# Reordering the opening of a two-layer attention and expert-choice kernel

**Profiler page.** The page is one execution under the profiler, slowest core; times in us unless marked ns, Lnnn a source line. Parts: engine busy times, 40 slices in busy tenths (PEclk is TensorE's granted clock), DMA queues, the critical chain, the costliest instruction groups (busy, mean ns, idle before and its releaser), DMA issues.

```text
span 442.0 us, 8170 instructions
## 1 busy us (share of the span) xinstructions
PE 404.9 (92%) x2666; PEld 341.4 (77%) x2666; DVE 269.7 (61%) x641; ACT 283.8 (64%) x533; POOL 193.2 (44%) x192
## 2 busy tenths in 40 slices
PE   1989978799999999999999999999999896889994
PEld 1557656678888888888888888888887784778893
DVE  3566444876676667667667667666666537883333
ACT  2255627568777777777777877777776356666430
POOL 6810212445765675676566577567565001000000
PEclk9999999999999999999999999999999995699998
DMA  8400000076000000000000000000000000000001
GB/s 232 127 1 0 3 0 1 0 196 234 1 1 1 1 0 2 2 1 1 2 2 0 0 0 1 0 0 0 1 0 2 0 1 1 1 1 0 2 0 49
DMA packets 7504, 9.63 MB, mean 22 GB/s; under 512 B 371, under 2 KB 4270, under 8 KB 7470
## 3 DMA queue, kind: packets, MB, share of 16 engines
q1 hardware_dynamic: 5646, 7.11, 5.3%
q10 hardware_dynamic: 1824, 2.10, 1.6%
HBM read 8.68 MB, written 0.52 MB: 21 GB/s over the span
## 4 chain that ended last, share of the span: by engine, by line
PE 81%; DVE 10%; issue 2%; ACT 2%; POOL 2%; DMA 1%; SPq 0%; DVEq 0%; ACTq 0%; POOLq 0%
PE pair L1424 26%; PE pair L1376 10%; PE pair L1395 7%; PE bank L1409 6%; PE bank L1414 6%; PE pair L1189 6%; PE pair L1642 1%; DMA film<-in_L_cond_film_w_dram 1%; PE bank L1189 1%; PE pair L1548 1%; PE pair L1341 1%; PE pair L1265 1%; PE pair L1587 1%; PE bank L1587 1%; DVE xn L814 1%
## 5 line engine op out<-in xcount | busy, mean ns | idle before, releaser
L1424 PE MATMUL pair<-v_s,probs_T 128*128 128x129 f32 x1024 | 128.4, 275 | 0.6 <-ACT probs_T L667 0.6
L1424 PEld LDWEIGHTS pair<-v_s,probs_T 128*128 128x128 f32 x1024 | 124.6, 191 | 4.8 <-ACT probs_T L667 0.9
L976 DVE TENSOR_REDUCE negmax<-pair 128x1 f32<-128x512 f32 x128 | 88.2, 689 | 50.2 <-PE pair L1395 49.9
L667 ACT ACTIVATE probs_T<-bank 128x512 f32<-128x512 f32 x128 | 73.1, 596 | 48.9 <-PE bank L1414 39.6
L482 POOL TENSOR_TENSOR q_s<-kq,k_s 64x512 fp32r<-64x512 f32 x29 | 37.2, 1283 | 77.8 <-DVE k_s L964 77.8
L1395 PE MATMUL pair<-k_s,q_s 128*128 128x512 f32 x128 | 59.4, 464 | 2.8 <-DVE negmax L976 2.5
L472 POOL TENSOR_TENSOR qk_rstd<-qk_ms,minus_half 128x8 f32<-128x8 f32 x32 | 53.2, 1661 | 2.6 <-POOL qk_ms L468 0.2
L1409 PE MATMUL bank<-q_s,k_s 128*128 128x512 f32 x128 | 50.9, 398 | 0.2 <-ACT probs_T L667 0.2
L1414 PE MATMUL bank<-q_shift,k_low 128*128 128x512 f32 x128 | 50.5, 395 | 0.2 <-DVE q_shift L983 0.2
L998 DVE SCALAR_TENSOR_TENSOR x_att<-pair,o_rec,x_att 128x128 f32<-128x128 f32 x128 | 38.6, 345 | 1.1
L482 POOL TENSOR_TENSOR k_low<-kq,k_s 64x512 fp32r<-64x512 f32 x29 | 36.7, 1266 | 2.2
(11 more groups left out here) (281 smaller groups left out, 691.9 us busy)
## 6 DMA issues: line engine op xcount, KB each, us to landing
fc_raw<-in_L_cond_fc2s_dram SPq DMA_DIRECT2D x1, 2048.0 KB, 14.9
x_in<-in_x_dram ACTq DMA_DIRECT2D x1, 512.0 KB, 4.3
w<-in_L_cond_mlp_w_dram SPq DMA_DIRECT2D x2, 256.0 KB, 3.5
wout<-in_L_cond_Wout_dram SPq DMA_DIRECT2D x1, 512.0 KB
b_all<-in_L_cond_b2s_dram SPq DMA_DIRECT2D x1, 512.0 KB, 11.4
out_dram<-final SPq DMA_DIRECT2D x2, 256.0 KB, 3.5
film<-in_L_cond_film_w_dram SPq DMA_DIRECT2D x2, 128.0 KB, 5.2
wq<-in_L_cond_q_w_dram SPq DMA_DIRECT2D x1, 64.0 KB, 7.3
```

Source lines behind the costliest of these rows:

```text
L667: act.activation(probs_T[:, k % 2, :], bank[2 + k % 2][:, :], ACT.Exp).then_inc(exp_done, 1)
L976: dve.tensor_reduce(negmax[:, c:c + 1], bank[0][:, :], AX, ALU.max, negate=True).then_inc(max_done, 1)
L1424: last = pe.matmul(pair4[:, c // 2, c % 2 * (D + 1):(c % 2 + 1) * (D + 1)], probs_T[:, k % 2, c * P:c * P + P], v_s[:, r % (2 * PAIRS), k, :],
```

**Timings so far.**

| | us |
|---|---|
| median of 3 runs | 447.02 (443.39 to 447.29) |
| the profiled execution's own time / its span | 443.76 / 442.0 |
| busy PE, DVE, ACT, POOL | 404.9, 269.7, 283.8, 193.2 |
| share of PE in the chain that ended last | 81% |
| busy PE in 0:5, 5:10, 10:15 | 0.00, 1.31, 4.46 |
| busy PE in 25:30, 30:35, 35:40 | 4.50, 4.26, 4.31 |
| busy PE in 60:65, 65:70, 75:80 | 3.54, 3.38, 3.65 |

**Computes.**

```python
# layer 0: x (2, 512, 128), cond (2, 128); film(x) = x * (1 + scale) + shift, with scale, shift = cond @ w + b
h = film(rmsnorm(x, norm1_w), cond, film1_w, film1_b)
Q, K, V = h @ q_w + q_b, h @ k_w + k_b, h @ v_w + v_b
x = x + softmax(Q @ K.T * D ** -0.5) @ V @ proj_w + proj_b
h = film(rmsnorm(x, norm2_w), cond, film2_w, film2_b)
x = x + gelu(h @ mlp_w1 + mlp_b1) @ mlp_w2 + mlp_b2
# layer 1: 16 heads of 64
h = layernorm(x, ln1_g, ln1_b) + silu(cond) @ W_ada.T + b_ada
q, k, v = heads(h @ Wqkv.T)
q, k = layernorm(q, qn_g, qn_b), layernorm(k, kn_g, kn_b)
x = x + heads_joined(softmax(q @ k.T / 8) @ v) @ Wout.T
gate = softmax(tok @ Wgate.T)                 # tok: the 1024 tokens
vals, idx = top_k(gate.T, 128)                # each of 8 experts takes 128 tokens
y = gelu(layernorm(tok[idx]) @ fc1s.T + b1s) @ fc2s.T + b2s
tok = tok.at[idx].add(y * vals)
```

**Change tried.** The load of `Wqkv` moves from ScalarE's queue to SyncE's, behind the weights of layer 0's first products and its broadcast biases. In the first attention VectorE makes the low half of a weight bank between the row maximum and the reciprocal. GpSimd sets only the first of three slots of the constant rows of `k_low` and `q_shift`, and SyncE's queue copies them to the other two. In the MLP stage TensorE turns the first half's norm before the projection of the second and makes one weight bank after the first four products; VectorE's and ScalarE's lists follow, the last two low halves go among the steps of the next norm, and the gate weights' turn goes behind the last up products. GpSimd takes the low halves of keys of pieces 0 and 1 from VectorE, ScalarE squares `xn` before it moves a query half, and TensorE makes 7 x 4 dummy transposes at the start.

```diff
@@ -260,7 +260,7 @@
                              "q_beside"))
-        tiles_ready, q_low_done = sem("tiles_ready"), sem("q_low_done")
+        first_slot_set, tiles_ready, q_low_done = sem("first_slot_set"), sem("tiles_ready"), sem("q_low_done")
         xaT_done, xaT_act, xaT_dve, logits_done, logits_sub, gate_exp, gate_ready = (
@@ -376,6 +376,7 @@
                   .then_inc(bcast_in, 16)
+            sp.dma_start(wqkv_raw[:, :, :], Wqkv.rearrange("(c p) d -> p c d", p=P)).then_inc(wqkv_in, 16)
             sp.dma_start(wada[:, :], W_ada).then_inc(wada_in, 16)
@@ -385,6 +386,12 @@
             sp.dma_start(wgate[:, :], Wgate).then_inc(wout_in, 16)
+
+            sp.wait_ge(first_slot_set, 2)
+            for t in (k_low, q_shift):
+                flat = t[HD:P, :, :, :].bitcast(F32).rearrange("p s h n -> p s (h n)")
+                sp.dma_start(flat[:, 1:PAIRS, :], flat[:, 0:1, :].to_broadcast([P - HD, PAIRS - 1, 2 * N]))\
+                  .then_inc(tiles_ready, 16)
@@ -445,14 +452,14 @@
             pool.wait_ge(xpb_ready, 1)
-            link(pool.memset(k_low[HD:P, :, :, :].bitcast(F32), 0.0))
-            link(pool.memset(k_low[HD:HD + NC, :, :, :].bitcast(F32), 1.0))
-            link(pool.memset(q_shift[HD:P, :, :, :].bitcast(F32), 0.0))
-            pool.memset(v_s[:, :, :, D:D + 1], 1.0).then_inc(tiles_ready, 1)
-            norm_scale(1, 0, EPS0)
-            norm_scale(1, 1, EPS0)
-
+            link(pool.memset(k_low[HD:P, 0, :, :].bitcast(F32), 0.0))
+            link(pool.memset(v_s[:, :, :, D:D + 1], 1.0))
+            pool.memset(k_low[HD:HD + NC, 0, :, :].bitcast(F32), 1.0).then_inc(first_slot_set, 1)
+            pool.wait_ge(first_slot_set, 1)
+            pool.memset(q_shift[HD:P, 0, :, :].bitcast(F32), 0.0).then_inc(first_slot_set, 1)
+            pool.wait_ge(first_slot_set, 2)
             for b in range(B):
+                norm_scale(1, b, EPS0)
                 at = slice(b * NC, b * NC + NC)
@@ -500,21 +507,27 @@
+            def low_k(p):
+
+                pool.wait_ge(highs_done, p + 1)
+                pool.wait_ge(rstd_done, {0: 2, 1: 2, 3: 5}[p])
+                pool.tensor_tensor(piece_at(k_low, p, 0, HD), kq_from(p)[0:HD, :, :],
+                                   piece_at(k_s, p, 0, HD).bitcast(F32), ALU.subtract).then_inc(lows_done, 2)
+
             piece_scale(0, 0, 0)
...
                 .then_inc(norm_in, 1)
+            low_k(0)
             norm_scale(2, 1, EPS1)
+            low_k(1)
             piece_scale(2, 2, 2)
...
             piece_scale(4, 4, 3)
-            pool.wait_ge(highs_done, 4)
-            pool.wait_ge(rstd_done, 5)
-            pool.tensor_tensor(piece_at(k_low, 3, 0, HD), kq_from(3)[0:HD, :, :],
-                               piece_at(k_s, 3, 0, HD).bitcast(F32), ALU.subtract).then_inc(lows_done, 2)
+            low_k(3)
             every_time(pool, time)
@@ -525,7 +538,6 @@
             act.dma_start(x_in[:, :, :], x.rearrange("b (c p) d -> p (b c) d", p=P)).then_inc(x_loaded, 16)
-            act.dma_start(wqkv_raw[:, :, :], Wqkv.rearrange("(c p) d -> p c d", p=P)).then_inc(wqkv_in, 16)
             act.wait_ge(x_loaded, 16)
@@ -585,7 +597,6 @@
             square(x_mid, 1)
-            copy_weights(QK_BANKS + WOUT_BANKS + 1)
@@ -595,14 +606,14 @@
                 gelu0(n)
-            for n in range(QK_BANKS + WOUT_BANKS + 2, W_BANKS):
+            for n in range(QK_BANKS + WOUT_BANKS + 1, W_BANKS):
                 copy_weights(n)
-            act.wait_ge(wT_done, W_BANKS + 1)
-            act.activation(wgate_T[:, :], bank[6][:, 0:E], ACT.Copy).then_inc(wT_copied, 1)
             act.wait_ge(norm_in, 1)
...
                 gelu0(n)
+            act.wait_ge(wT_done, W_BANKS + 1)
+            act.activation(wgate_T[:, :], bank[6][:, 0:E], ACT.Copy).then_inc(wT_copied, 1)
             act.wait_ge(norm_T, 5)
@@ -635,6 +646,8 @@
                     wait(act, lows_done, 4 if isinstance(p, int) and p == 3 else 2 * p)
+                if isinstance(p, int) and p in (2, 3):
+                    act.wait_ge(q_low_done, p - 1)
                 act.activation(kq_from(p).rearrange("p h n -> p (h n)"), turn_bank(p)[:, :], ACT.Identity,
@@ -653,8 +666,8 @@
-                if isinstance(p, int) and p == 3:
-                    act.wait_ge(q_low_done, 1)
+                if isinstance(p, int) and p in (0, 1, 3):
+                    act.wait_ge(q_low_done, min(p + 1, 3))
                 else:
@@ -691,16 +704,16 @@
-            act.wait_ge(tiles_ready, 1)
+            act.wait_ge(tiles_ready, 32)
             for p in range(2):
...
             piece_affine(0)
+            act.wait_ge(norm_in, 2)
+            square(xn, 1)
             q_high(0, 0)
             piece_affine(1)
-            act.wait_ge(norm_in, 2)
-            square(xn, 1)
             k_high_beside(0, 0)
@@ -890,14 +903,14 @@
                        .then_inc(max0_done, 1)
+                if 2 <= g <= QK_BANKS + 1:
+                    weights_low(g - 2)
                 if g:
...
                        .then_inc(p0_ready, 1)
-                if 2 <= g <= QK_BANKS + 1:
-                    weights_low(g - 2)
                 if g == 2:
@@ -907,16 +920,14 @@
             sum_squares(1, 0)
+            scaled(1, 0, x_mid)
             attended0(1)
-            scaled(1, 0, x_mid)
             batch_out0(1)
...
             sum_squares(1, 1)
+            scaled(1, 1, x_mid)
             weights_low(QK_BANKS + WOUT_BANKS + 1)
-            scaled(1, 1, x_mid)
             into_h(1)
-            for n in range(QK_BANKS + WOUT_BANKS + 2, W_BANKS):
-                weights_low(n)
@@ -938,7 +949,9 @@
                .then_inc(norm_in, 1)
+            weights_low(QK_BANKS + WOUT_BANKS + 2)
             sum_squares(2, 0)
+            weights_low(QK_BANKS + WOUT_BANKS + 3)
             scaled(2, 0, xn)
@@ -979,7 +992,7 @@
                 if isinstance(u, int) and u == 0:
-                    dve.wait_ge(tiles_ready, 1)
+                    dve.wait_ge(tiles_ready, 32)
                 dve.tensor_tensor(q_shift[HD:HD + NC, r // 2 % PAIRS, r % 2, :].rearrange("p (c n) -> p c n", c=NC),
@@ -1026,13 +1039,11 @@
             piece_high(0, 0)
-            low_here(0, HD, q_s).then_inc(lows_done, 1)
-            low_here(0, 0, k_low).then_inc(lows_done, 1)
+            low_here(0, HD, q_s).then_inc(q_low_done, 1)
             sum_squares(2, 1)
             piece_high(1, 1)
-            low_here(1, HD, q_s).then_inc(lows_done, 1)
+            low_here(1, HD, q_s).then_inc(q_low_done, 1)
             scaled(2, 1, xn)
-            low_here(1, 0, k_low).then_inc(lows_done, 1)
             row_max(0, 0)
@@ -1189,9 +1200,16 @@
+            def keep_busy(times, dst=bank[5]):
+
+                for _ in range(times):
+                    turn4(dst, [ident[:, :]] * 4)
+
             pe.wait_ge(consts, 1)
+            keep_busy(4)
             pe.wait_ge(early_in, 16 * len(early_loads))
             pe.transpose(bank[0][:, 0:EARLY], early_rows[:, :], ident[0:EARLY, 0:EARLY]).then_inc(cols_T, 1)
+            keep_busy(2)
             pe.wait_ge(cols_ready, 1)
@@ -1202,6 +1220,7 @@
             film_products(bank[4], film1).then_inc(film1_done, 1)
+            keep_busy(1)
@@ -1324,8 +1343,8 @@
             make_weights(QK_BANKS + WOUT_BANKS)
+            turn_norm(1, 0)
             proj0(1)
-            make_weights(QK_BANKS + WOUT_BANKS + 1)
@@ -1344,20 +1363,20 @@
-            turn_norm(1, 0)
             pe.wait_ge(mlp_in, 32)
...
                 up0(n)
+            make_weights(QK_BANKS + WOUT_BANKS + 1)
             turn_norm(1, 1)
...
                 make_weights(n)
-            pe.wait_ge(w_split, SPLITS)
-            pe.transpose(bank[6][:, 0:E], wgate[:, :], ident[0:E, 0:E]).then_inc(wT_done, 1)
             pe.wait_ge(h_dve, 2)
...
                 up0(n)
+            pe.wait_ge(w_split, SPLITS)
+            pe.transpose(bank[6][:, 0:E], wgate[:, :], ident[0:E, 0:E]).then_inc(wT_done, 1)
             turn_norm(2, 0)
@@ -1461,11 +1480,6 @@
             down0(1, range(NC // 2, NC))
-            def keep_busy(times, dst=bank[5]):
-
-                for _ in range(times):
-                    turn4(dst, [ident[:, :]] * 4)
-
             turn_piece(0, 0)
@@ -1486,7 +1500,7 @@
             keep_busy(1, bank[3])
-            pe.wait_ge(tiles_ready, 1)
+            pe.wait_ge(tiles_ready, 32)
             scores_T(0, 0, 0)
...
             scores_T(0, 0, 1)
```

**Forecast.** Up to about 90 us a chain of short steps across engines bounds the kernel, then nearly always busy TensorE, so early savings reach the end whole. Terms sum to 10.4 us; 447.0 less 10.4 is 436.6; predicted 436.8 us, range 433 to 441.

**Outcome.** Change in run time: -2.8%.

The changed kernel takes 433.26 us (median of 4 runs, 432.62 to 434.66), the kernel before 446.39 (443.39 to 447.29) beside it. The ratio is 0.972, with a 95% interval of 0.967 to 0.978. The profiled execution took 433.23 us, and its span 431.5 for 442.0.

What follows compares the result with a forecast made beforehand.

Steps and rivals of the forecast that it cites:

- the opening: Up to the first scores: FiLM weights land earlier, 1.5 us, and first products run at the second speed, 1.5 us.
- the rounds of the first attention: First attention, about three rounds: low weight half made before reciprocal and scaling, 1.8 us together; shorter scaling, 0.7 us.
- the MLP's entry: MLP stage: norm's turn no longer follows projection and weights, 1.5 us; scaling beside GpSimd's addition gets 0.7 us back.
- the two low halves: MLP: the low halves ending at 63.8 us move into the shadow of square and power, freeing 2 us.
- an earlier landing of the FiLM weights: Opening: with the fused weights' load behind them, FiLM weights land by about 7 us for 8.9, worth 1.5 us.
- products at speed: Opening: dummy transposes ahead bring the first query and key products to the second speed, 0.86 us for 1.71; 1.5 us.
- the long scaling of `p` beside the GpSimd fill: First attention: the scaling taking 1.47 us beside the fill should take 0.5, worth 0.7 us after overlap.
- the scaling of the second norm: MLP, before the down products: the scaling taking 1.76 us beside GpSimd's addition gets 0.7 us back.
- Ahead of the first scores of layer 1: Before the first scores the key half, 0.59 us, leaves VectorE: 0.7 us.
- none of the added GpSimd operations should end a chain: Added work, including 1.3 us operations on GpSimd, was forecast to end no chain of steps.
- The strongest way to a slower kernel: First attention: fused weights and late rows land after the first scores, TensorE waits for both, time 450 us.

**Why the prediction was right in its total, and where its steps missed.**

The prediction was 436.8 us with a range of 433 to 441 (447.0 less its sum of 10.4 us would be 436.6); 433.26 lies in the range, 0.26 us from its lower end. The main cause of the gain is that four stretches of short steps ahead of layer 1's loop were shortened, and that TensorE, nearly full from there on, handed the lead through: the opening by 2.89 us, the rounds of the first attention by 2.25, the MLP's entry by 1.39 and the wait ahead of the first block output by 2.93, together 9.46. Each of the four was undone in a run of its own, in whole or in part, and its time came back: with two low weight halves alone put back ahead of the first block output the kernel took 436.57 us for 433.26, and the first projection of layer 1 started 3.02 us later.

That the sum of 10.4 us met the 10.5 us between the two traced spans is in part luck. At the first shift row 9.5 us were won: the terms were too large by 0.8 us in the MLP's entry, 0.7 ahead of layer 1 and 0.3 in the rounds, and too small by 0.9 at the two low halves. Another 1.24 us came in the stage behind the loop, of which the forecast said nothing.

- **The opening, forecast 3.0 us, measured 2.9.** The first scores started at 16.12 us for 19.01. The forecast had 1.5 us for an earlier landing of the FiLM weights and 1.5 for products at speed. With the late load of the fused weights but no dummy transposes the first scores started at 17.92 us: 1.09 us ahead of the kernel before, and 1.80 behind the changed one (435.38 us in all). So the load order is worth 1.1 us and the dummies 1.8. The landing gave less than forecast because a second wait ended soon after it: VectorE scaled the second half of `x` at 9.76 us for 10.67, held by GpSimd's power and no longer by the FiLM steps behind the load, and TensorE's turn waited for it. With the fused weights loaded first again but the dummies kept, the first scores came 4.32 us later than in the changed kernel and 1.43 later than in the kernel before (436.81 us in all). The forecast took the two as a sum; together they were one, but the dummies without the load order gained nothing. Why is not settled: TensorE idled 2.01 us behind them for the load, but the second group of dummies had run slowly already (1.97 us for 1.09).
- **The clock in the opening.** The granted clock is recorded as 1.00 from 10 to 15 us in both kernels, though the first query products took 1.71 us before the change and 0.86 after, as they would at 1.2 and at 2.4 GHz. One execution with dummies shows the fall itself: the granted clock stood at 0.80, 0.50 and 0.85 in three stretches of 2 us from 10 us on, and the first scores came 1.70 us later. TensorE had idled 1.22 us ahead of its second turn, but 1.21 us as well in the execution that kept its speed. So the dummies' gain did not come in every execution, and what decided it stays open. The Trainium skill, "TensorE: Matmul & The Clock Gate", Part 1, has an idle array at 1.2 GHz and a busy one at 2.4, and says that how many matmuls run slow differs from run to run of one kernel; the traces agree, as of five profiled executions with the same dummies and the same late load (each of another kernel, alike up to there) four had the short duration and one did not.
- **The rounds of the first attention, forecast 1.8 us from the order and 0.7 from the fills, measured 2.2 and 0.** Each round ended with VectorE's subtraction for the low weight half, and TensorE's next weights waited for it. With the low half alone put back behind the scaling, the rounds took 16.24 us as they had before (16.27), for 14.03; there are four of them and not about three, as forecast; that kernel took 436.25 us, of which a later landing of the late rows (small loads of norm weights and biases) explains about one microsecond. The step that failed is that the long scaling of `p` beside the GpSimd fill was taken to be on the path. With all fills back in GpSimd two scalings took 0.88 and 0.97 us for 0.49, and TensorE's next step moved by nothing.
- **The MLP's entry, forecast 1.5 us from the order and 0.7 from the scaling beside GpSimd's addition, measured 1.2 and 0.2.** The step that failed is that the scaling of the second norm, 1.76 us beside GpSimd's addition, was the only wait ahead of the down products; the earlier turn was right in kind and 0.3 us too large. With the old order of the turns alone the down products came 1.22 us later, once the execution's late first scores are taken off, and the whole took 434.30 us. The change won 1.39 us there, which leaves 0.17 for the scaling. In the kernel before, the last GELU ahead of the down products ended at 56.80 us and the products began at 57.01, so the scaling had little to give back: a second chain ended nearly with it. With the old order and a short scaling, 0.69 us, the down products waited for that GELU. The kernel before:

```profile
56.11 0.69 ACT L593 ACTIVATE u<-pair,cols 128x512 f32<-128x512 f32 x1 [0.17 <-PE pair L1333]
...
57.01 3.74 PE L1341 MATMUL pair<-w,u 128*128 128x128 f32 x32
```

- **The two low halves, forecast 2 us, measured 3.0.** The mechanism was right and the size was not. The two subtractions take 1.2 us; what the forecast gave too little is VectorE's wait for the high halves. In the kernel before it idled 4.47 us for them. The down products that the block output needs ended at about 60.8 us (TensorE began the next ones at 60.68), so 1.7 us of that idle time and the 1.2 us of the subtractions held the output up, 2.9 together:

```profile
60.68 1.71 PE L1306 MATMUL pair<-wout_T,wqkv_raw 64*128 64x128 f32 x16
...
62.50 1.29 DVE L885 TENSOR_TENSOR w_lo<-pair,w_hi 128x512 fp32r<-128x512 f32 x2 [4.47 <-ACT w_hi L563]
63.71 0.68 DVE L926 TENSOR_TENSOR x_att<-x_mid,pair 128x512 f32<-128x512 f32 x1
```

- **Ahead of the first scores of layer 1, forecast 0.7 us, measured 0.** The key half left VectorE as said, and ScalarE made the square of `xn` earlier: the first scores gained 0.44 us, and the scaling of `xn` started 10.35 us ahead of the kernel before (75.67 for 86.02), where the first projection had been 9.44 ahead. But GpSimd's new 1.27 us subtraction ran beside that scaling, which took 1.76 us for 0.69, and at the first shift row the lead was 9.47 again. GpSimd's other new subtraction, 72.02 to 73.75 us, is in the chain that ended last too: the mean square of the norm stood behind it, though its sum was ready at 73.33. The step that failed is that none of the added GpSimd operations should end a chain. This is read from the traces; no run here gives the subtractions back to VectorE. The Trainium skill, "SBUF — State Buffer", "Who interferes with whom" and the summary, says that a VectorE instruction with two inputs in SBUF contends with a GpSimd instruction that reads SBUF, and that the later one waits for the whole of the other. The trace agrees nearly: the scaling began at 75.67 us, 0.05 us behind the subtraction, and ended 0.54 us after it, where alone it takes 0.69. The other subtraction began 0.10 us behind a VectorE one of that kind, which kept its 0.69 us, and took 1.73 us for 1.27.
- **The strongest way to a slower kernel,** the fused weights and the late rows landing after the first scores, came true in small, for the late rows. In the changed kernel's trace the late rows released TensorE's weight load at 17.93 us, just as its scores ended, and cost nothing; in the kernel with the low half put back behind the scaling they held it to 18.91, idle for 0.88 us. SyncE's issue of the load ahead of them had taken 7.22 us there, for 5.97.

What is not explained is the size of the difference of medians, 13.1 us for the 10.5 us of the two profiled spans. The kernel before measured 446.39, 444.23 and 445.05 us in three comparisons, single runs from 442.28 to 447.29, and the changed one 432.62 to 434.66 in one. Part of this spread is in the stage behind the loop, which this change does not touch. It took 78.7 us in the one trace of the kernel before, 77.5 in the changed kernel's and 77.0 to 77.5 in those of the six others with one part undone. In it each expert's 128 tokens are found by a search of its gate scores, three bits at a time, and TensorE came back from the half clock in a different place of that search. First the kernel before, by stretches, then the changed kernel:

```profile
368.00:384.00 16.00, 12.79 (x91) 9.99 (x92) 13.75 (x70) 12.15 (x36) 2.07 (x3) 0.50 0.00 1
384.00:386.00 2.00, 1.64 (x21) 1.31 (x18) 1.47 (x8) 1.51 (x3) 0.00 (x0) 1.00 0.03 8
```

```profile
356.60:372.60 16.00, 11.49 (x82) 8.85 (x82) 12.34 (x61) 11.71 (x35) 2.08 (x3) 0.50 0.01 2
372.60:374.60 2.00, 2.00 (x18) 1.79 (x16) 1.46 (x9) 1.03 (x3) 0.00 (x0) 0.74 0.00 0
```

After the gate logits the clock came back 20.7 us in the one case (384.0 less 363.31) and about 19.6 in the other (373.6 less 354.05), with the fall some 1.0 us earlier too. That the 1.24 us won there are all the clock's is likely, but no run here isolates it.

**What to carry to other kernels.**

Ask of each off-path step in an in-order engine what it waits for, and not only how long it takes: two subtractions of 0.65 us cost 3.0 us where they stood, because the next block's output queued behind their wait. A long row in a chain of waits is worth its excess only if no second chain ends just after it: two scalings slowed by GpSimd, priced at 0.7 us each, were worth 0 and 0.2, and the earlier landing of a load gave 1.1 us for 1.5. Work moved to an engine that is mostly idle can slow the engine that it left: 0.9 us won ahead of a scaling, by subtractions moved to GpSimd and a square made earlier, were lost again as the scaling ran beside one of them. Try dummy work together with the change that closes the gap behind it: here it gained 1.8 us with that change and nothing without.

**What the runs showed of the hardware that was not expected.**

- A granted clock of 1.00 does not say that TensorE runs at full speed near the start: products took double (1.71 us a pair for 0.86) in stretches recorded as 1.00 in the kernel before.
- A scaling beside a GpSimd fill ended 0.28 or 0.29 us after the fill did in all three cases, whatever its start: in the kernel before at 23.28 us with the fill's end at 22.99, and with the full fills put back at 19.73 with 19.44 and at 22.60 with 22.32. With the full fills, a subtraction from PSUM in the middle of the second of these fills took its usual 0.68 us.
- SyncE's queue took 5.97 us to issue the 64 KB load behind the 1.5 MB one, for 0.43 us before, so everything behind it was issued some 6 us later. In the five other kernels with that order it took 6.33 to 7.27 us, and 0.49 with the 1.5 MB load back on ScalarE's queue. The changed kernel:

```profile
5.81 0.85 SPq L379 DMA_DIRECT2D wqkv_raw<-in_L_cond_Wqkv_dram  x1
...
6.71 5.97 SPq L380 DMA_DIRECT2D wada<-in_L_cond_W_ada_dram  x1
...
12.72 0.29 SPq L382 DMA_DIRECT2D late_rows<-in_L_cond_norm_w_dram  x1
```
